# A three-layer interaction network in fp32r passes: the product buffers moved by 128 bytes in SBUF

**Profiler page.** How to read it: one execution, slowest core, us unless ns; L and a number is a source line. 1 busy time by engine, 2 the same in 40 slices (tenths; PEclk the granted TensorE clock), 3 DMA queues, 4 the chain that set the end, 5 groups by cost and what they waited for, 6 DMA issues and landing times.

```text
span 2058.6 us, 31653 instructions
## 1 busy us (share of the span) xinstructions
PE 2020.2 (98%) x7656; PEld 1410.2 (69%) x7656; DVE 1929.6 (94%) x1879; ACT 1863.6 (91%) x2634; POOL 1907.1 (93%) x844
## 2 busy tenths in 40 slices
PE   4999999999999999999999999999999999999997
PEld 2666677766776666776676777667766667666675
DVE  6999999999999999999999999999999999999996
ACT  4999999999999999999999999999999999999995
POOL 2999999999999999999999999999999999999996
PEclk9999999999999999999999999999999999999999
DMA  9877877777777787778777777877777777688760
GB/s 216 192 167 172 185 166 159 178 177 162 181 169 166 168 179 177 167 166 180 167 166 184 170 160 175 178 168 176 166 177 166 172 183 168 158 179 178 160 140 23
DMA packets 263535, 346.90 MB, mean 169 GB/s; under 512 B 101408, under 2 KB 101408, under 8 KB 263264
## 3 DMA queue, kind: packets, MB, share of 16 engines
q1 hardware_dynamic: 262608, 345.14, 74.4%
q10 hardware_dynamic: 912, 1.59, 0.3%
HBM read 345.53 MB, written 17.84 MB: 177 GB/s over the span
## 4 chain that ended last, share of the span: by engine, by line
PE 94%; POOL 1%; SPq 1%; ACT 1%; DMA 1%; issue 1%; DVE 1%; DVEq 0%; ACTq 0%; POOLq 0%
PE z L406 68%; PE z L394 21%; PE uz L415 2%; PE uz L420 1%; PE z L397 1%; PE z L396 1%; POOL prodl L331 1%; DMA x_chunks<-in_r_x_dram 0%; SPq L205 0%; SPq L212 0%; DMA x<-x_chunks 0%; ACT prodh L468 0%; DVE prod L618 0%; SPq L216 0%; SPq L226 0%
## 5 line engine op out<-in xcount | busy, mean ns | idle before, releaser
L331 POOL TENSOR_TENSOR prodl<-prod,prodh 128x1024 fp32r<-128x1024 f32 x768 | 1824.7, 2407 | 108.2 <-ACT prodh L468 99.9
L468 ACT CAST prodh<-prod 128x1024 fp32r<-128x1024 f32 x768 | 790.5, 1045 | 48.0 <-PE z L406 41.1
L406 PE MATMUL z<-prodh,w1Th 128*128 128x512 f32 x2048 | 816.0, 398 | 7.0 <-POOL prodl L331 5.8
L406 PE MATMUL z<-prodh,w1Tl 128*128 128x512 f32 x2048 | 809.6, 395 | 0.0
L406 PE MATMUL z<-prodl,w1Th 128*128 128x512 f32 x2048 | 808.3, 395 | 0.0
L406 PEld LDWEIGHTS z<-prodh,w1Th 128*128 128x128 f32 x2048 | 385.4, 188 | 149.6 <-issue 56.5
L394 PE MATMUL z<-prod,w0T 128*128 128x512 f32 x1024 | 464.1, 596 | 7.4 <-DVE prod L612 6.0
L406 PEld LDWEIGHTS z<-prodh,w1Tl 128*128 128x128 f32 x2048 | 385.1, 188 | 91.9
L406 PEld LDWEIGHTS z<-prodl,w1Th 128*128 128x128 f32 x2048 | 385.7, 188 | 89.3
L632 DVE TENSOR_TENSOR prodl<-dp,prodh 128x512 fp32r<-128x512 f32 x512 | 349.7, 683 | 65.9 <-ACT prodh L474 65.7
L474 ACT CAST prodh<-dp 128x512 fp32r<-128x512 f32 x512 | 298.7, 583 | 68.7 <-DVE dp L627 38.9
(11 more groups left out here) (58 smaller groups left out, 808.0 us busy)
## 6 DMA issues: line engine op xcount, KB each, us to landing
xlo<-x_chunks SPq DMA_DIRECT2D x512, 256.0 KB, 6.3
xhi<-x_chunks SPq DMA_DIRECT2D x512, 256.0 KB, 4.3
x<-x_chunks SPq DMA_DIRECT2D x512, 64.0 KB, 1.9
x_chunks<-in_r_x_dram SPq DMA_DIRECT2D x132, 64.0 KB, 2.4
xa<-x_chunks SPq DMA_DIRECT2D x64, 128.0 KB, 4.9
xb<-x_chunks SPq DMA_DIRECT2D x64, 128.0 KB, 4.5
xq<-x_chunks SPq DMA_DIRECT2D x128, 64.0 KB, 4.5
x_chunks<-x_chunks SPq DMA_DIRECT2D x124, 64.0 KB, 2.2
```

Source lines behind the costliest of these rows:

```text
L331: nc.gpsimd.tensor_tensor(prodl[:, part(n, j), :], prod1[:, part(n, j), :], prodh[:, part(n, j), :].bitcast(F32), ALU.subtract).then_inc(s ...
L406: mm = nc.tensor.matmul(z, w, p, start=first and t == FIRST[n] and m == 0, stop=last and t == FIRST[n] + COUNT[n] - 1 and m == len(passes) ...
L468: nc.scalar.copy(prodh[:, part(n, j), :], prod1[:, part(n, j), :]).then_inc(s_hi[n], 1)
```

**Timings so far.**

- median of 3 runs: 2060.26 us (2060.24 to 2063.59)
- profiled execution, its own time: 2060.46 us
- its span: 2058.6 us
- TensorE busy: 2020.2 us (98%)
- GpSimd busy: 1907.1 us (93%)
- VectorE busy: 1929.6 us (94%)
- ScalarE busy: 1863.6 us (91%)
- chain that ended last, share of TensorE: 94%
- granted TensorE clock: 0.997

**Reference program.**

```python
def _cin(x, Ws, bs):
    B, F, D = x.shape
    h = x
    directs = []
    for i, (W, b) in enumerate(zip(Ws, bs)):
        O = W.shape[0]; H = h.shape[1]
        z = jnp.einsum('bhd,bmd,ohm->bod', h, x, W.reshape(O, H, F))
        z = jax.nn.relu(z + b[None, :, None])
        if i < n_layers - 1:
            half = O // 2
            h, direct = (z[:, :half, :], z[:, half:, :])
        else:
            direct = z
        directs.append(direct)
    return jnp.sum(jnp.concatenate(directs, axis=1), axis=-1)
```

**Change tried.**

`prod1` had 6240 fp32 elements per partition (24,960 bytes, 48 x 512 + 384). It now has 6272 (25,088 bytes, 49 x 512). Two 64-byte buffers, `z2s` and `z2c`, which stood behind `v`, now stand behind `ident` at the end. By the sizes in the listing every other buffer up to `w1Tl` is a multiple of 512 bytes. So the buffers between, `prodh`, `prodl`, `direct`, `h2` and `v`, start 128 bytes later, at 0 instead of 384 modulo 512 counted from the first buffer; `sums` and the weights `w0T`, `w16h`, `w16l`, `w1Th`, `w1Tl` start where they did, at 0 modulo 512. No instruction, shape or wait changes.

```diff
@@ -69,7 +69,7 @@
         WDBL = 3 * F * (2 * F + 1)
-        prod1flat = sb("prod1", [P, max(NPROD * C, WDBL)])
+        prod1flat = sb("prod1", [P, -(-WDBL // P) * P])
         prod1 = prod1flat[:, 0:NPROD * C].rearrange("p (t n) -> p t n", n=C)
         prodh = sb("prodh", [P, 2 * NT, C], F32R)
         prodl = sb("prodl", [P, 2 * NT, C], F32R)
@@ -77,8 +77,6 @@
         h2 = sb("h2", [P, 2, C])
         v = sb("v", [P, C])
         z2 = v[0:BUFS, :]
-        z2s = sb("z2s", [P, CB])
-        z2c = sb("z2c", [P, CB])
         sums = sb("sums", [P, B])
@@ -100,6 +98,8 @@
         small = sb("biases_and_qsel", [P, 7])
         b0s, b1s, b2s = (small[:, n:n + 1] for n in range(3))
         ident = sb("ident", [P, P])
+        z2s = sb("z2s", [P, CB])
+        z2c = sb("z2c", [P, CB])
         qsel = small[:, 3:7]
```

**Estimate beforehand.** The prediction took TensorE to bound the kernel, with layer-1 matmuls back to back at 233.3 ns each. It put the gain from equal places at 0: 2060.3 + 0 = 2060.3 us, range 2050 to 2067.

**After the run.** Faster: a run takes 1.6% less time than it did.

| | before | after |
|---|---|---|
| median | 2060.77 us (4 runs) | 2028.20 us (2027.61 to 2028.47, 4 runs) |
| ratio | | 0.9839, 95% interval 0.9822 to 0.9856 |
| span of the profiled execution | 2058.6 us | 2025.8 us |
| granted TensorE clock | 0.997 | 0.998 |

The kernel is 1.6% faster, 32.6 us. The instructions of every engine are the same, in the same order. First the longest pieces of the chain of waits after, between 900 and 1100 us (start us, us, what): a round of four chunks, which answers to the earlier trace rows.

A forecast was written before the change was run, and what follows sets the result against it.

The forecast's parts named there:

- What bounds the kernel: Whole loop: TensorE bounds it, 94% of the chain of waits; each nanosecond of the 6144 layer-1 matmuls' step is worth 6.1 us.
- Equal places cost what unequal ones cost: Layer-1 matmuls: products and weights starting equal modulo 512 bytes take the same step as unequal ones; gain 0, same 0.68.
- its way to a slower time: Layer-1 matmuls: weight and product reads, starting at equal places, meet; 6144 x 1.1 ns = 6.8 us, 2067 us; slower 0.15.
- The named way to a gain: Layer-1 matmuls: part of the 20 ns of step above 213 ns is a read conflict and goes; up to 123 us; faster 0.17.
- GpSimd: Work on the products: comes next after TensorE; would have to slow by about 140 ns an operation before it bound the loop.

**Why the prediction was wrong.**

**The main cause.** The kernel went from 2060.8 to 2028.2 us, 1.6%, because the 6144 layer-1 matmuls stand 226.7 ns apart, once settled, instead of about 233 (48 in 10.88 us, before 11.15 or 11.20). While TensorE streams a product (PE) it loads the next matmul's weights (PEld), as the timeline of before shows (start us, us, engine, line, operation):

```profile
995.45 0.39 PE L406 MATMUL z<-prodl,w1Th 128*128 128x512 f32 x1
995.45 0.19 PEld L406 LDWEIGHTS z<-prodh,w1Tl 128*128 128x128 f32 x1
```

When products and weights start 384 bytes apart modulo 512, as before, the settled steps are slower than when they start at equal places. That it is the difference between these two places was shown in both directions. With the products left where they were and only the layer-1 weights moved to the same place modulo 512, the kernel took 2032.1 us. With the products moved and the weights moved as well, so that the old difference came back, it took 2059.7 us. With the products alone moved and the result buffers left where they were, it took 2027.6 us. With the other engines' writes into the products cut to 32 of 512 columns, at the old places, the runs of 48 still took 11.20 us, so those writes are no part of it. That the streamed product meets the weights loaded at that moment, and not others, is argued from the timeline: all layer-1 weights lie alike modulo 512, and no run separates them.

**What bounds the kernel: right.** The forecast said that TensorE alone sets the time and that each nanosecond of the layer-1 step is worth 6.1 us. Worked from the start times in the trace, the mean step between layer-1 matmuls fell by 5.7 ns, from 232.83 to 227.16; 5.7 x 6.1 is 35 us, and the time fell by 32.6 us, as TensorE's waits grew by 2.6 us.

**"Equal places cost what unequal ones cost": wrong, and this step carried the forecast.** The forecast was no change, 2060.3 us within 2050 to 2067. It read the price of equal places from one pair that lay equal already, the last layer-0 matmul (`prod16r` with `w16l`), whose step to the next start was 0.234 us on average over 18 places. The average was not far off: over 125 places it is 232.7 ns, so the 1.1 ns on which the forecast built its way to a slower time was not there either. But this step does not tell what places cost. It was 232.5 ns in the changed kernel, where the pair's two places are equal, and 232.5 ns too with the layer-1 weights moved by 384 bytes, where they are not; meanwhile the settled layer-1 steps went from 233 to 226.7 ns in both. The pair is the second fp32r matmul behind the fp32 ones of layer 0. With the products moved to 64 bytes past a multiple of 512 and the pair itself unmoved, its step was 224 or 225 ns in half of the chunks and 235 or 236 in the other half. So its step depends also on the stream around it; what sets it was not tried. A control has to stand in the same stretch of the same stream as what it stands for.

**The named way to a gain, up to 123 us: the mechanism was right and its size was a bound.** It said that part of the 20 ns by which a step exceeded 213 ns (512 columns at 2.4 GHz) could be a conflict of the two reads and go; 123 us is all of it. The pair was the only ground for setting it aside. About 6 ns went, and 13.4 ns stay in the settled step of 226.7 ns, the shortest at any place that was tried. What those are stays open.

**GpSimd: right.** It was said not to bind, nor to slow with its operands' places. Its subtraction took 2407 ns before and 2406 ns after, and its idle time in front of those fell from 108.2 to 77.8 us: nearly the same work in a span that is 32.8 us shorter.

**Two reads of one engine.** The Trainium skill, "SBUF — State Buffer", section "Who interferes with whom", gives TensorE two SBUF read ports, one for the moving operand and one for weight loads, calls them independent, and says that TensorE and ScalarE never wait on anyone. As far as other engines go the run with few writes agrees: 11.20 us for 48 matmuls with the other engines' writes into the products and with most of them left out. That the two reads are independent of each other this case does not bear out: with nothing changed but buffers' places, 48 matmuls take 10.88 or 11.20 us, and the measurement decides.

**What to carry to other kernels.**

Where matmuls with fresh weights stand back to back, compare the settled step with columns over clock, and try streamed and stationary buffers at places that are equal modulo 256 bytes; here an odd-sized buffer in the allocation cost 1.6% of the time. Here a pad of 128 bytes was all it took, and one run with a shifted buffer answers it. Take a control for such a step from the middle of a run of like matmuls and not from a step at a turn between two kinds, and see that it moves when its own places are moved.

**What the runs showed of the hardware that was not expected.**

The step of one engine that reads two buffers depends on how far apart the two start: 10.88 to 10.91 us for 48 matmuls at a difference of 0 or 256 bytes modulo 512, 11.00 at 64, 11.15 to 11.20 at 384. At equal places the settled steps vary by 0.5 ns (standard deviation by place in the chunk); at the old difference, worked from start times, their means go up and down from one place to the next, between 229 and 239 ns. Not every step answers to the places: that of the last layer-0 matmul was 232.4 to 232.7 ns on average in two kernels with its streamed product and the loaded weights at equal places and in two with unequal ones. What makes this was not seen.
